# A fused attention block on one core: the loop over units written out, self-attention heads transposed in pairs, fewer waits

**Profile.** The page is one execution under the profiler, slowest core; times in us unless marked ns, Lnnn a source line. Parts: engine busy times, 40 slices in busy tenths (PEclk is TensorE's granted clock), DMA queues, the critical chain, the costliest instruction groups (busy, mean ns, idle before and its releaser), DMA issues.

```text
span 1620.9 us, 50232 instructions
## 1 busy us (share of the span) xinstructions
PE 1433.0 (88%) x17059; PEld 1063.7 (66%) x17059; DVE 1243.3 (77%) x3379; ACT 1132.1 (70%) x2993; POOL 467.2 (29%) x557
## 2 busy tenths in 40 slices
PE   3379999999999999999999999999999999999975
PEld 1146667766676776666677666667676676767654
DVE  2657787888788788878878887887888788888863
ACT  2667777787777778777777877776877777787741
POOL 1223322332332233233223323322232331323320
PEclk8589999999999999999999999999999999999998
DMA  7422221122222112222211222221122222112200
GB/s 196 162 66 74 77 76 48 37 64 75 75 75 75 50 36 64 75 75 75 75 48 38 64 75 75 75 75 36 48 65 75 75 75 75 36 48 65 60 5 7
DMA packets 80618, 108.10 MB, mean 67 GB/s; under 512 B 7580, under 2 KB 62788, under 8 KB 80584
## 3 DMA queue, kind: packets, MB, share of 16 engines
q1 hardware_dynamic: 80584, 107.65, 23.2%
HBM read 69.54 MB, written 29.69 MB: 61 GB/s over the span
## 4 chain that ended last, share of the span: by engine, by line
PE 46%; DVE 22%; issue 11%; POOL 9%; ACT 9%; DMA 1%; DVEq 0%; POOLq 0%; ACTq 0%; SPq 0%
POOL a_len L1620 7%; PE ps_t L593 5%; PE ps_o L609 5%; DVE a_len L1303 4%; PE ps_a L723 4%; PE ps_f L507 4%; PE ps_a L715 4%; PE ps_f L509 4%; PE ps_f L508 4%; PE ps_a L705 3%; DVE a_raw L1309 2%; ACT aqT L1075 2%; PE ps_s L507 2%; PE ps_s L508 2%; PE ps_s L509 2%
## 5 line engine op out<-in xcount | busy, mean ns | idle before, releaser
L928 ACT ACTIVATE S<-S,x_nmx 128x256 f32<-128x256 f32 x512 | 255.2, 500 | 23.1 <-DVE x_nmx L1234 18.9
L1234 DVE CUSTOM_DVE_ANT_0 S<-ps_s,bias 128x256 f32<-128x256 f32 x512 | 205.8, 419 | 75.8 <-issue 39.2
L940 ACT ACTIVATE pT<-ps_t 128x256 f32<-128x256 f32 x512 | 174.1, 379 | 76.5 <-PE ps_t L593 75.8
L1620 POOL TENSOR_TENSOR a_len<-a_len,half 128x16 f32<-128x16 f32 x64 | 209.5, 3273 | 9.0
L593 PE MATMUL ps_t<-ident,S 128*128 128x128 f32 x1024 | 173.1, 282 | 19.8 <-ACT pT L940 14.1
L1574 POOL TENSOR_SCALAR x_rs<-x_mv 128x1 f32<-128x1 f32 x32 | 9.6, 298 | 511.0 <-DVE x_mv L1182 510.9
L583 PE MATMUL ps_s<-kst,qst 128*128 128x256 f16 x512 | 126.9, 279 | 31.5 <-DVE x_nmx L1234 14.7
L593 PEld LDWEIGHTS ps_t<-ident,S 128*128 128x128 f32 x1024 | 117.4, 143 | 39.2 <-issue 25.6
L1309 DVE TENSOR_TENSOR a_raw<-a_raw,a_len 128x1024 f32<-128x1024 f32 x64 | 78.6, 1227 | 36.3 <-POOL a_len L1620 36.3
L507 PE MATMUL ps_f<-zT,f_loraB 128*128 128x128 f16 x512 | 102.9, 220 | 3.2 <-ACT f_h L1057 3.2
L509 PE MATMUL ps_f<-zT,f_loraB 128*128 128x128 f16 x512 | 102.8, 220 | 0.0
(11 more groups left out here) (227 smaller groups left out, 4731.3 us busy)
## 6 DMA issues: line engine op xcount, KB each, us to landing
ctxT<-in_ctxT SPq DMA_DIRECT2D x32, 512.0 KB, 4.1
k_hbm<-kT SPq DMA_DIRECT2D x32, 512.0 KB, 3.0
kst<-k_hbm SPq DMA_DIRECT2D x32, 512.0 KB, 4.6
kst<-negm SPq DMA_DIRECT2D x32, 256.0 KB, 3.1
q_hbm<-qT SPq DMA_DIRECT2D x64, 128.0 KB, 1.8
kst<-k_hbm SPq DMA_DIRECT2D x32, 256.0 KB, 3.3
qst<-q_hbm SPq DMA_DIRECT2D x32, 256.0 KB, 4.7
x_ld<-in_x SPq DMA_DIRECT2D x32, 128.0 KB, 4.1
```

Of the source, the lines that this page charges most:

```text
L928: go(S[:, t % S_BUFS, :], S[:, t % S_BUFS, :], ACT.Exp, bias=x_nmx[:, t:t + 1], scale=-1.0, accum_out=x_sum[:, t:t + 1]).then_inc(sem["exp ...
L940: go(pT[:, t % PT_BUFS].rearrange("p c m -> p (c m)"), ps_t[t % 2][:, 0:2 * P], ACT.Copy)\
L1234: nc.vector.tensor_tensor_reduce(out=S[:, t % S_BUFS, :], in0=ps_s[t % 2][:, 0:TK], in1=bias[:, pair, :], scale=-1.0, scalar=BIG, op0=ALU. ...
L1620: tt(ln, ln, half[:, 0:AH], ALU.pow).then_inc(sem["a_len"], 1)
```

**Starting point.**

| what | value |
|---|---|
| runs shown | 1621.12, 1625.89, 1628.73 us; median 1625.89 |
| the profiled execution | 1622.73 us, span 1620.9 us |
| busy in it | PE 88%, DVE 77%, ACT 70%, PEld 66%, POOL 29% of the span |
| DMA | 108.10 MB, mean 67 GB/s, queue 1 at 23.2% of 16 engines |
| granted clock of PE | 0.977 on the mean of the span |

**Task.**

```python
x = x + _L0_xattn_ref(ctx_1024, _layernorm(x), mask, ...)   # 16 heads of 16, 256 keys, relative bias, mask
x = x + _L0_attn_ref(_layernorm(x), ...)                    # 16 heads of 64, 64 keys + 2 null keys, causal
x = x + _L0_ffn_ref(_layernorm(x), ...)                     # 1024 wide, 2 of 8 low-rank experts
```

```python
k = jnp.concatenate([nk, k], axis=2); v = jnp.concatenate([nv, v], axis=2)
q = _l2norm(q) * q_scale; k = _l2norm(k) * k_scale
sim = jnp.einsum('bhid,bhjd->bhij', q, k) * SCALE + slopes * bias
attn = jax.nn.softmax(jnp.where(causal, -neg, sim), axis=-1)
out = jnp.einsum('bhij,bhjd->bhid', attn, v).transpose(0, 2, 1, 3).reshape(b, n, h * dh) @ Wout
```

**Modification.** All 34 passes are written out, so every semaphore value is a plain number. 54 lines with a wait go and 16 come; the order on an engine, or a wait that comes before on the same engine, has to stand in for those that go. `x_bias` keeps a single wait, for its scores. The three tables have new numbers.

The self-attention's probabilities go to a tile `aP` without the null keys, and two heads (128 columns) are transposed at once. `av` holds the values of two heads above one another, and `a_pv` runs on 64 rows. The null keys' probabilities are scaled by POOL into `aN` (four copies), transposed by PE, split by ACT and DVE into `pN`, and enter the output projection by one more matmul with `nv`, the null values times the output weights, which the set-up works out. The order of the rows in the output weights changes on the host.

In the order of `SLOT` on PE, `x_scores` 3 and 4 now stand on either side of `x_turn_probs` 0 and `f_first` 0, `x_scores` t never ahead of `x_turn_probs` t-4; `a_pv` stands behind `a_turn_probs` 1, the null transpose, `x_turn_probs` 10, `x_scores` 13 and 14 and `x_turn_probs` 11, with `x_scores` 15 and `f_y` behind it. On ACT `x_copy_v` 0 comes ahead of the second copy of the keys, and behind `a_copy_probs` 0 come `f_split_hid` 0, `x_exp` 11, the null copy, `a_copy_probs` 1, `f_split_hid` 1 and `x_exp` 12. On DVE `a_unit` 1 comes ahead of `a_place_keys` 1, and the null split ahead of `x_bias` 13.

```diff
-        def steps(eng, step):
-            for i in range(3):
-                step(i, True, i >= 1, i >= 2)
-            with eng.Fori(3, UNITS - 1) as i:
-                step(i, True, True, True)
-            for i in range(UNITS - 1, UNITS + 2):
-                step(i, i < UNITS, i - 1 < UNITS, True)
+        def steps(step):
+            for i in range(UNITS + 2):
+                step(i, i < UNITS, 1 <= i <= UNITS, i >= 2)
...
             def setup_nulls():   # PE
...
+                pe.wait_ge(sem["split_lo"], len(pieces))
+                pe.wait_ge(sem["nv_split"], 2)
+                for c in range(APAIRS):
+                    last = mm3(ps_a[1][:, 0:D], lambda k: hT[:, k, c, :], lambda k: a_wo[:, k, c, :],
+                               c == 0, c == APAIRS - 1)
+                last.then_inc(sem["set_pe"], 1)
+                pe.wait_ge(sem["nv_split"], 5)
...
             def a_turn_probs(u, n):
-                pe.wait_ge(sem["a_soft"], at("a_soft", u, 10 if n >= 2 else 7))
-                if n >= 2:
-                    pe.wait_ge(sem["ap_copied"], at("ap_copied", u, n - 1))
+                pe.wait_ge(sem["a_soft"], at("a_soft", u, 10 if n else 7))
                 for j in range(4):
-                    last = turn(ps_a[(n + 1) % 2][0:AK, j * P:(j + 1) * P], aS[:, 4 * n + j, :], ident[:])
+                    pair = 4 * n + j
+                    last = turn(ps_a[1 - n][:, j * P:(j + 1) * P],
+                                aP[:, 2 * pair:2 * pair + 2, :].rearrange("p h k -> p (h k)"), ident[:])
...
+            def a_turn_nulls(u):
+                pe.wait_ge(sem["nulls_scaled"], at("nulls_scaled", u, 1))
+                pe.wait_ge(sem["ap_copied"], at("ap_copied", u, 1))
+                turn(ps_a[1][:, 0:P], aN[:].rearrange("p r h n -> p (r h n)"), ident[:])\
+                    .then_inc(sem["nulls_turned"], 1)
+            def a_pv(u):
+                pe.wait_ge(sem["ap_copied"], lone(pe, "ap_copied", u, 2))
+                pe.wait_ge(sem["nulls_copied"], lone(pe, "nulls_copied", u, 2))
+                for h in range(AH):
+                    low, to, c = h % 2 * AD, h // 2 % 2 * AD, h // QUAD
                     for b in range(BU):
+                        last = mm(ps_a[h % 2][to:to + AD, c * P + b * TQ:c * P + (b + 1) * TQ],
+                                  av[low:low + AD, b, h // 2, :],
+                                  apT[low:low + AD, h // 2, b * TQ:(b + 1) * TQ], start=True, stop=True)
...
             def a_out(u):
...
+                mm(ps_a[1][:, 0:D], pN[:], nv[:], start=False, stop=True).then_inc(sem["ao_done"], 1)
...
             def a_copy_v(u, n):   # ACT
                 for b in range(BU):
-                    go(av[0:TQ, b, n * 512:(n + 1) * 512], ps_a[1 - n][b * TQ:(b + 1) * TQ, :],
-                       ACT.Copy, scale=DOWN).then_inc(sem["av_copied"], 1)
+                    src = ps_a[1 - n][b * TQ:(b + 1) * TQ, :].rearrange("p (m r c) -> p m r c", m=4, r=2)
+                    for r in range(2):
+                        last = go(av[r * TQ:(r + 1) * TQ, b, 4 * n:4 * n + 4, :], src[:, :, r, :],
+                                  ACT.Copy, scale=DOWN)
+                    last.then_inc(sem["av_copied"], 1)
...
+            def a_copy_nulls(u):
+                act.wait_ge(sem["nulls_turned"], at("nulls_turned", u, 1))
+                go(pN[:], ps_a[1][:, 0:P], ACT.Copy, scale=UP).then_inc(sem["nulls_copied"], 1)
...
             def x_bias(u, t):   # DVE
-                dve.wait_ge(sem["scores_done"], lone(dve, "scores_done", u, t + 1))
-                if t >= S_BUFS:
-                    dve.wait_ge(sem["probs_turned"], lone(dve, "probs_turned", u, t - S_BUFS + 1))
-                elif seen(u - 1):
-                    dve.wait_ge(sem["probs_turned"], lone(dve, "probs_turned", u - 1, last_user(t, S_BUFS) + 1))
+                dve.wait_ge(sem["scores_done"], at("scores_done", u, t + 1))
...
-                tt(aS[:, h, :], aS[:, h, :], a_sum[:, h].unsqueeze(2).broadcast_to([P, 8, AK]), ALU.mult)\
+                tt(aP[:, h, :], aS[:, h, 0:TQ], a_sum[:, h].unsqueeze(2).broadcast_to([P, 8, TQ]), ALU.mult)\
...
+            def a_split_nulls(u):
+                dve.wait_ge(sem["nulls_copied"], at("nulls_copied", u, 1))
+                half_rows = slice(P // 2, P)
+                stt(pN[half_rows, :], ps_a[1][half_rows, 0:P], UP, pN[half_rows, :], ALU.mult, ALU.subtract)\
+                    .then_inc(sem["nulls_copied"], 1)
...
+            def a_scale_nulls(u):   # POOL
+                pool.wait_ge(sem["a_soft"], lone(pool, "a_soft", u, 9))
+                tt(aN[:], aS[:, :, TQ:AK].unsqueeze(1).broadcast_to([P, 4, AH, NNULL]),
+                   a_sum[:].unsqueeze(1).unsqueeze(3).broadcast_to([P, 4, AH, NNULL]), ALU.mult)\
+                    .then_inc(sem["nulls_scaled"], 1)
```

More of the change, by code:

```diff
@@ L143 @@
 ONCE = ("consts", "rel_loaded", "ident_loaded", "pick_loaded", "table_stored", "table_loaded", "set_pe", "set_act", "set_dve", "set_pool",
-        "half", "split_hi", "split_lo", *(f"staged{n}" for n in range(12)))
+        "half", "nv_split", "split_hi", "split_lo", *(f"staged{n}" for n in range(12)))
 def constants():
@@ L642, in a_turn @@
                 if n == 0:
-                    if seen(u - 1):
-                        pe.wait_ge(sem["apv_copied"], at("apv_copied", u - 1, 2))
+                    pass
                 else:
@@ L843, in step @@
                             a_turn_probs(ua, n)
+                        for n in due(table, "pe_a_turn_nulls", s):
+                            a_turn_nulls(ua)
                         for n in due(table, "pe_a_pv", s):
-                            a_pv(ua, n)
+                            a_pv(ua)
                     if do_f:
@@ L979, in a_copy_turned @@
                 else:
-                    if seen(u - 1):
-                        act.wait_ge(sem["aq_done"], at("aq_done", u - 1, 2))
                     for c in range(KD):
@@ L997, in a_copy_raw @@
                    ps_a[1 - n][:], ACT.Copy, scale=DOWN).then_inc(sem[copied], 1)
-                if seen(u - 1) and n == 0:
-                    act.wait_ge(sem["a_sumsq"], at("a_sumsq", u - 1, which + 1))
                 go(a_sq[:, which, 8 * n:8 * n + 8, :].rearrange("p h d -> p (h d)"),
@@ L1118, in step @@
                             a_copy_probs(ua, n)
+                        for n in due(table, "act_a_copy_nulls", s):
+                            a_copy_nulls(ua)
                         for n in due(table, "act_a_copy_pv", s):
@@ L1171, in setup, with setup_nulls @@
                     .then_inc(sem["set_dve"], 1)
+            def setup_nulls():
+                dve.wait_ge(sem["nv_split"], 3)
+                for first in (32, 96):
+                    rows = slice(first, first + 32)
+                    stt(nv[rows, :], ps_a[1][rows, 0:D], DOWN, nv[rows, :], ALU.mult, ALU.subtract)\
+                        .then_inc(sem["nv_split"], 1)
             def split_lo(n):
@@ L1516, in step @@
                             a_softmax_end(ua, n)
+                        for n in due(table, "dve_a_split_nulls", s):
+                            a_split_nulls(ua)
                         for n in due(table, "dve_a_split_pv", s):
@@ L1614, in a_length @@
                 pool.wait_ge(sem["a_sumsq"], lone(pool, "a_sumsq", u, which + 1))
-                if seen(u - 1):
-                    pool.wait_ge(sem["a_unit"], lone(pool, "a_unit", u - 1, which + 1))
                 ln = a_len[:, which, :]
@@ L1657, in step @@
                             a_keep(ua)
+                        for n in due(table, "pool_a_scale_nulls", s):
+                            a_scale_nulls(ua)
                     if do_f:
@@ L1686 @@
     null = a["L0_attn_null_kv"].reshape(AH, NNULL, 2, AD)
+    null_vT = np.zeros((2, AD, APAIRS, AH, NNULL), dtype=np.float32)
+    for h in range(AH):
+        null_vT[h // 2 % 2, :, h % 2 * 4 + h // QUAD, h, :] = null[h, :, 1, :].T
     arrays = dict(
```

248 lines of the change are left out of this document (79 added, 169 removed).

**Estimate beforehand.** PE, busy 44.01 of 47.28 us a pass, was taken to set the pace. From 1622.7, -18.8 (loop), -19.2 (attention) and +6 (set-up) gave 1590.7; 1 added for the median made 1592 us, range 1555 to 1617.

**After the run.** The edit saved 2.6% of the run time.

The changed kernel takes 1582.63 us (median of 4 runs, 1581.17 to 1583.16) against 1625.22 for the kernel before in the same comparison: ratio 0.974 [0.971, 0.976]. The forecast was 1592. The profiled execution took 1582.87 us.

The account below looks back on a forecast made before the run.

Parts of the forecast that it names:

- loop written out: Passes 3 to 30: plain numbers replace register values, saving 0.67 us a pass, -18.8 us in all, bounds -14.6 and -22.4.
- fewer waits: All engines: 54 removed wait calls priced at nothing, since their partner is long done; bounds 0 and +13 us.
- attention, in its order: Self-attention: 1.47 us less PE work behind `a_scores`, 0.6 a unit counted as arriving, -19.2 us; bounds +25.3 and -47.0.
- set-up: Between pass 0 and 1: new serial work for the null values, net +6 us, bounds +3 and +9.
- trial in pass 2: Pass 2 of the kernel before, already written out: 42.93 us from `x_residual` to `x_merge` against 43.60 in a loop pass.
- not much smaller than 3.3: Sign of being right: PE's idle time per pass stays near its earlier 3.27 us.
- gap of 0.7 on PE ahead of `a_pv`: Sign of being right: PE stands idle about 0.7 us before `a_pv` in each pass.
- The other reorderings of the first and last passes: First and last passes: remaining changes of order put at 0, between -4 and +3 us.
- The instruction stream: Rival, chance 0.05: each new instruction packet stops PE, 4.2 packets a pass; at 0.4 us each about 1646 us.
- The attention saving is eaten: Rival, chance 0.20: the null path runs in series on in-order queues and `a_pv` stays at 2.06 us; 1611 us.
- everything through: Rival, chance 0.22: waits ahead of `a_scores` shrink too and the whole 1.47 us arrives; 1564 us.
- the prediction's 0.4 for that order: `x_scores4` behind `x_turn_probs0` and its exponential: up to 0.4 us of PE waiting a pass, covered by waits ahead of `a_scores`.

Follow-up runs that it names:

- e1: The kernel before with its loop written out and nothing else changed (old order, old attention, all waits): 1591.8 us, ratio 0.979.
- e3: The changed kernel with 48 of its removed waits put back: 1593.4 us, ratio 0.978 to the kernel before.
- e9: The changed kernel with only the removed second wait of `x_bias` put back: 1583.7 us.
- e8: The changed kernel without the null path in the passes (scaling, transpose, copy, split, last matmul of `a_out`), set-up kept: 1568.9 us.
- e2: e1 with the three new order tables but the old attention, all waits kept: 1622.5 us, ratio 0.998 to the kernel before.
- e5: e1 with the new attention but the old order tables, all waits kept: 1625.3 us, ratio 0.998 to the kernel before.
- e11: The changed kernel with extra, unread matmuls on PE in gaps ahead of the set-up, in pass 1 and passes 32 and 33: 1573.0 us, ratio 0.967 to before.
- e12: e5 without the null path in the passes (scaling, transpose, copy, split, last matmul of `a_out`): 1596.6 us.
- e10: The changed kernel with `x_exp` 0 moved ahead of the first two copies of the attention's values on ACT: 1628.4 us.

**Why the prediction was right, point by point.**

The time is right in part by luck: four of the five terms are off, by 7 to 15 us, two one way and two the other, and only the set-up was sized well. Loop and waits gave 22.9 us more than forecast, attention and ends 15.6 less. In the spans of the profiled executions:

| term | predicted | measured | from |
|---|---|---|---|
| loop written out | -18.8 | -33.9 | before to e1 |
| fewer waits | 0 | 30 x -0.26 = -7.8 | e3 to after, passes |
| attention, in its order | -19.2 | 30 x -0.37 = -11.1 | e1 to e3, passes |
| set-up | +6 | +5.8 | first `x_residual`, e1 to after |
| pass 1 and the end | 0 | +3.5 and +4.0 | e1 to after |
| sum | -32 | -39.5 (-39.8 by the spans) | |

**The loop** was mis-sized. The trial in pass 2 was the right row, and its 0.67 up to `x_merge` came back (42.92 in e1, 42.93 in pass 2). The step that was mis-sized is the last piece: "DVE waits 1.02 us before `x_residual`, against 0.57 in a later loop pass and 0.44 in pass 2" was turned into 0.13 at most. The waits of one instruction don't measure a stretch: the piece from `x_merge` to `x_residual` is 0.43 shorter, and pass 2 could not show it, as its own ran into the loop. PE's row beside it held a hint: in the loop `x_residual` starts 0.33 behind the end of PE's last matmul (840.44 + 0.27), in e1 0.04. Where the trial is spoilt a bound has to stay open; mine ended at -22.4.

**The waits.** "I price them at nothing: their partner is long done" failed by 0.26 a pass. The one that I named as not free, `x_bias`, is free (e9), and its row was read wrongly: the 0.71 ends with `issue` (the profile saw nothing that it waited for) and not with a transpose, and in e1, which keeps that wait, the same instruction idles 0.61 until its own scores are there (`PE ps_s`). What the other waits cost shows behind `x_residual`, in a serial chain of short steps.

**The attention.** PE's side held: `a_pv` was put at 1.26 and takes 1.24; PE is busy 42.87 a pass (near 42.5 forecast). What is let through was walked as 0.6, and with the waits kept it is 0.37; with the 0.26 of the waits the sum comes near 0.6 again, by chance. PE's waits fell to 2.68 a pass, where I had named "not much smaller than 3.3" as a sign of being right. The gap of 0.7 on PE ahead of `a_pv` is 0.21, since other transposes and scores fill it; POOL's scaling of the nulls, put at 0.5, takes 0.94 (mean of the page's row below) and ends ahead of the transpose that needs it. The null path is 0.43 a pass (e8). The walk took the new order as what makes room for the attention. e2 and e5 show more: order and attention, as tried there, cost 0.92 and 0.66 a pass alone and gain 0.37 together, so pricing one of them by itself would have had the wrong sign.

```profile
L1573 POOL TENSOR_TENSOR aN<-aS,a_sum 128x128 f32<-128x128 f32 x32 | 30.0, 936 | 368.7 <-DVE a_sum L1305 368.7
```

**Set-up and ends.** The set-up is right in its parts too. PE's timeline of the changed kernel, the first matmul of `nv`, of `x_k` and of `x_out`:

```profile
84.46 0.37 PE L507 MATMUL ps_a<-a_wo,hT 128*128 128x256 f16 x1 [3.08 <-DVE hT L1135]
...
91.13 0.39 PE L507 MATMUL ps_s<-ctxS,wk 128*128 128x512 f16 x1 [1.39 <-DVE nv L1147]
...
93.95 0.27 PE L507 MATMUL ps_o<-wo,oT 128*128 128x256 f16 x1
```

The 24 matmuls for `nv` take 0.21 us each, about 5.1 (put at 4.8), and `x_k` then 2.6, as forecast, without the 0.22 of a transpose among its matmuls. It starts 7.7 later than at 83.42: the 6 that I named for it are the net, behind `x_k`.

"The other reorderings of the first and last passes I put at 0, between -4 and +3" missed 7.5 us in all. The granted clock is lower there: 0.89 in pass 1, where e1 has 1.00, and 0.84 in the first part of the end, where e1 has 0.96:

```profile
88.93:131.21 42.28, 33.05 (x379) 21.72 (x378) 29.34 (x76) 31.70 (x85) 12.19 (x14) 1.00 0.24 70
...
1516.83:1558.00 41.17, 30.90 (x356) 21.70 (x356) 26.07 (x59) 17.49 (x34) 9.49 (x12) 0.96 0.01 5
```

For the end e11 shows that this is the cause, as it gives back 6.9 us with the clock at 1.00. In pass 1 it gives back 1.45 of the 3.5, with the clock at 0.96; whether the other 2 us are clock, filler or the order itself is open.

**The rivals.** The instruction stream is out: its queue went from 21 packets to 135, 4 a pass as estimated, and each of the 31 periods takes 45.4 to 45.8. *Runtime: NRT & Kernel Launch* of the Trainium skill (section Instruction fetch mechanics) has blocks fetched ahead in sequence; these even periods agree, as do those of e1 behind pass 1 (46.2 to 46.4, 137 packets). What it says of jumps can't be told apart here from the register work of the loop: both sit in the 0.56 to 1.11 us.

"The attention saving is eaten" did not come about in the changed kernel, where `a_pv` takes 1.24. But the path that it named has a price: 0.43 a pass there (e8), and 0.88 in the old order (e12), where it eats the whole saving.

Of "everything through" one half happened: the waits ahead of `a_scores` fell from 1.5 to 0.5, and a new one of 0.66 at `x_turn_probs` 0 took part of their place, as the prediction's 0.4 for that order had it. A pass of 45.55 lies between the forecast's 46.0 and the 45.3 that I had called wrong.

**What to carry to other kernels.**

A loop with semaphore values in registers is worth writing out before its order is tuned further, and the waits that order on an engine already ensures should go; here most of what they cost showed in a chain of short steps. A hand-made order belongs to the work that it was made for: a new part is priced together with its order, or the sign can be wrong. In the first and last passes of a pipeline look at the granted clock, not only at the work.

**What was not expected of the hardware.**

- A wait whose partner is long done is not always free: 48 lines with one cost 0.26 us a pass as plain numbers and 0.51 with values from registers, though the 16 waits of `x_bias` cost 0.01.
- Useless work on PE can make a stretch shorter. The granted clock was 0.89 on the mean of pass 1 and 0.84 in the first part of the end, and set-up, pass 1 and the end together shrank by 9 us when 253 useless matmuls filled their gaps.
- In a steady pass too the clock can drop to half behind a gap: 11 of 31 passes of e10 took 47.7 to 48.1 us instead of 46.33, about 1.5 more.
